# Four ratios with copies and tangents between them, and the fourth adjacency scaled ahead of the differences

### What does this kernel compute?

```python
# layer 1: x_i, x_j of the same graph, c = 1
att = sigmoid(left[:, :, None] + right[:, None, :] + att_b) * adj
sub = mobius_add(-p1, p2)                    # for all pairs i, j
x_local = 2 / lam * arctanh(clip(norm(sub))) * sub / norm(sub)
support_t = einsum('bij,bijd->bid', att, x_local)
x = expmap(x, support_t)
# layer 3, four times (weights folded with wu beforehand)
src = nodes @ ws + bs; dst = nodes @ wd + bd
src_agg = einsum('bjv,bij->biv', src, l2norm(adj, 2))
dst_agg = einsum('bjv,bji->biv', dst, l2norm(adj, 1))
nodes = tanh(concat([src_agg, nodes @ wn + bn, dst_agg]) @ wu + bu)
```

### What does the change do?

Only the stretch with both layer 1 and layer 3 changes. ScalarE's order becomes item 0 (copies, tangents), copies of item 1, ratio 0, tangents 1, ratio 1, copies 2, ratio 2, tangents 2, ratio 3, copies 3, the four weight scales, tangents 3, and then the table load; before, it was the four ratios, items 0 to 2, the four scales, copies 3, the table load, and tangents 3 only behind the next load. VectorE scales the fourth adjacency right behind the third, ahead of the four differences; before, it came behind them. GpSimd splits item 0 and the fourth adjacency ahead of the four totals, item 1 behind total 1 and item 2 behind total 3. The number of operations is the same, and TensorE's list is untouched.

```diff
--- before.py
+++ after.py
@@ -697,17 +697,22 @@
                     split_adjacency(1)
                     if l1:
                         split_adjacency(2)
+                        split_items(range(1))
+                        split_adjacency(3)
                 if l1:
                     for b in range(GB):
                         pool.wait_ge(sem["diff_ready"], a * GB + b + 1)
                         nc.gpsimd.tensor_tensor(pair[:, b, 0], pair[:, b, 0], pair[:, b, 1], ALU.add).then_inc(sem["total_ready"], 1)
+                        if l3 and b in (1, 3):
+                            split_items(range(1 + b // 2, 2 + b // 2))
                 if l1 and not l3:
                     for b in range(GB):
                         pool.wait_ge(sem["coef_ready"], a * GB + b + 1)
                         nc.gpsimd.tensor_tensor(gate[:, b], pair[:, b, 0], gate[:, b], ALU.mult).then_inc(sem["weight_ready"], 1)
-                if l3:
-                    if not l1:
-                        split_adjacency(2)
+                if l3 and l1:
+                    split_items(range(3, NORM_ITEM))
+                elif l3:
+                    split_adjacency(2)
                     split_items(range(1))
                     split_adjacency(3)
                     split_items(range(1, NORM_ITEM))
@@ -1009,11 +1014,9 @@
                     act.wait_ge(sem["gate_made"], a * GB + b + 1)
                     nc.scalar.activation(gate[:, b], bank_a[:, b % 2], ACT.Sigmoid).then_inc(sem["sigmoid_ready"], 1)
 
-                def lengths():
-
-                    for b in range(GB):
-                        act.wait_ge(sem["diff_ready"], a * GB + b + 1)
-                        nc.scalar.activation(diff[:, b], diff[:, b], ACT.Exp, scale=0.5).then_inc(sem["s_ready"], 1)
+                def length(b):
+                    act.wait_ge(sem["diff_ready"], a * GB + b + 1)
+                    nc.scalar.activation(diff[:, b], diff[:, b], ACT.Exp, scale=0.5).then_inc(sem["s_ready"], 1)
 
                 def weight_scales():
 
@@ -1121,18 +1124,30 @@
                     act.wait_ge(sem["gated"], a * GB + GB)
                     layer0_keep_adjT(z_, 0)
                     layer0_keep_adjT(z_, 1)
-                if l1:
-                    lengths()
+                if l1 and not l3:
+                    for b in range(GB):
+                        length(b)
                 if l0:
                     layer0_scaled(z_)
                     layer0_keep_adjT(z_, 2)
                     layer0_keep_adjT(z_, 3)
-                if l3:
+                if l3 and l1:
+                    keep_items(range(1))
+                    keep_copies(1)
+                    length(0)
+                    keep_f(g, 1)
+                    length(1)
+                    keep_copies(2)
+                    length(2)
+                    keep_f(g, 2)
+                    length(3)
+                    keep_copies(3)
+                elif l3:
                     keep_items(range(3))
                 if l1:
                     weight_scales()
                 if l1 and l3:
-                    keep_copies(3)
+                    keep_f(g, 3)
                     act.preload_act_table_set(LN_EXP_TABLES)
                 if l1:
                     artanh_logarithms()
@@ -1151,7 +1166,6 @@
                 if l1:
                     act.preload_act_table_set(GELU_TABLES)
                 if l1 and l3:
-                    keep_f(g, 3)
                     keep_f(g, 4)
                     keep_items(range(5, TANH_ITEM))
                 elif l3:
@@ -1851,6 +1865,7 @@
                     scale_adjacency(1)
                     clamps(3)
                     scale_adjacency(2)
+                    scale_adjacency(3)
                 else:
                     for i in range(2):
                         dve.wait_ge(sem["h3_kept"], g * 2 + i + 1)
@@ -1866,9 +1881,7 @@
                 if l1:
                     for b in range(GB):
                         differences(b)
-                    if l3:
-                        scale_adjacency(3)
-                    else:
+                    if not l3:
                         owners(a)
                     for b in range(GB):
                         clip(b)
```

### What does the profiler show before the change?

The page is one execution under the profiler, slowest core; times in us unless marked ns, Lnnn a source line. Parts: engine busy times, 40 slices in busy tenths (PEclk is TensorE's granted clock), DMA queues, the critical chain, the costliest instruction groups (busy, mean ns, idle before and its releaser), DMA issues.

```text
span 480.9 us, 8736 instructions; the slowest of 8 cores (471.1 to 480.9 us)
## 1 busy us (share of the span) xinstructions
PE 368.9 (77%) x2867; PEld 321.7 (67%) x2867; DVE 358.3 (75%) x1216; ACT 273.1 (57%) x734; POOL 201.1 (42%) x177
## 2 busy tenths in 40 slices
PE   1624176479697899795874969999789986699997
PEld 1424122368695799685443869998579975589996
DVE  3849868968998899788999699976898746852111
ACT  4632096599306784445865765435687539666431
POOL 6104105540542797541497212212399643682110
PEclk9975555679689899897787979999999998599999
DMA  7996000000101120000000000003422000000001
GB/s 138 40 240 155 26 0 1 0 0 8 46 0 63 50 67 24 8 2 0 1 1 0 2 0 2 1 2 101 149 66 67 3 5 1 1 1 2 1 0 45
DMA packets 20875, 15.86 MB, mean 33 GB/s; under 512 B 3984, under 2 KB 17936, under 8 KB 20816
## 3 DMA queue, kind: packets, MB, share of 16 engines
q1 hardware_dynamic: 20816, 15.16, 13.9%
HBM read 13.97 MB, written 1.18 MB: 32 GB/s over the span
## 4 chain that ended last, share of the span: by engine, by line
PE 46%; DVE 27%; ACT 8%; DVEq 5%; issue 5%; DMA 4%; SPq 3%; POOL 2%; ACTq 0%
PE n_bank_d L2034 6%; PE n_bank_b L2011 4%; PE n_bank_d L2243 4%; PE n_bank_d L2244 4%; PE n_bank_d L2242 4%; PE n_bank_c L2011 3%; DMA all_W<-in_L_gnn_W 3%; PE n_bank_c L2244 2%; PE n_bank_c L2243 2%; PE n_bank_c L2242 2%; DVE n_bank_a L1450 2%; PE n_bank_a L2058 2%; PE n_bank_d L2041 2%; PE n_bank_b L2021 1%; PE n_bank_b L2372 1%
## 5 line engine op out<-in xcount | busy, mean ns | idle before, releaser
L563 POOL TENSOR_TENSOR v_prstd<-v_pvar,all_neg_half 128x8 f32<-128x8 f32 x22 | 39.6, 1800 | 45.3 <-DVE v_pvar L1446 45.3
L657 POOL TENSOR_TENSOR v_fT_low<-v_fT_whole,v_fT 128x256 fp32r<-128x256 f32 (+1 forms) x26 | 21.6, 832 | 66.9 <-ACT v_fT L837 66.7
L1864 DVE TENSOR_TENSOR v_sd_low<-v_sd_whole,v_sd 128x512 fp32r<-128x512 f32 x16 | 14.0, 880 | 37.8 <-ACT v_sd L822 37.7
L557 POOL TENSOR_TENSOR v_diag<-v_value,all_ident 128x512 f32<-128x512 f32 x40 | 41.3, 1050 | 1.6 <-PE n_bank_d L2041 1.6
L2034 PE MATMUL n_bank_d<-v_diag,v_msg 128*128 128x128 f32 x320 | 39.8, 278 | 0.0
L2242 PE MATMUL n_bank_c<-all_l_w,v_fT 128*128 128x256 f32 x112 | 39.3, 351 | 0.0
L891 ACT ACTIVATE v_msg<-n_bank_a 128x512 f32<-128x512 f32 x44 | 24.8, 591 | 24.9 <-PE n_bank_a L2058 21.2
L2034 PEld LDWEIGHTS n_bank_d<-v_diag,v_msg 128*128 128x128 f32 x320 | 37.6, 192 | 0.4
L2244 PE MATMUL n_bank_c<-all_l_w,v_fT_low 128*128 128x256 f32 x112 | 32.6, 291 | 0.0
L2243 PE MATMUL n_bank_c<-v_l_w_low,v_fT 128*128 128x256 f32 x112 | 32.5, 290 | 0.0
L1450 DVE SCALAR_TENSOR_TENSOR n_bank_a<-n_bank_b,v_prstd,all_bc_L_gnn_g 128x128 f32<-128x128 f32 x96 | 26.0, 350 | 5.0 <-POOL v_prstd L563 3.8
(11 more groups left out here) (388 smaller groups left out, 1289.4 us busy)
## 6 DMA issues: line engine op xcount, KB each, us to landing
v_spread<-slot_rows SPq DMA_DIRECT2D x20, 256.0 KB, 3.2
v_adj<-in_adj SPq DMA_DIRECT2D x8, 256.0 KB, 6.8
v_adj_l<-in_adj SPq DMA_DIRECT2D x8, 256.0 KB, 3.8
v_ring<-in_x SPq DMA_DIRECT2D x2, 512.0 KB, 10.0
out_x<-v_xout SPq DMA_DIRECT2D x8, 128.0 KB, 2.1
v_wu<-in_L_gnn_wu SPq DMA_DIRECT2D x4, 192.0 KB, 3.1
v_spread<-over_rows SPq DMA_DIRECT2D x2, 256.0 KB, 3.2
all_W<-in_L_gnn_W SPq DMA_DIRECT2D x2, 128.0 KB, 12.6
```

The source lines that it names most:

```text
L557: nc.gpsimd.tensor_tensor(diag[step % 2][:, some], value[:, some, rank:rank + 1].broadcast_to((P, HALF, D)), ident[:].rearrange("p (a d) - ...
L563: nc.gpsimd.tensor_tensor(prstd[:, step % 2], pvar[:], minus_half, ALU.pow).then_inc(sem["prstd_ready"], 1)
L657: return nc.gpsimd.tensor_tensor(low, whole, high, ALU.subtract)
```

### How long did it take before?

| | before |
|---|---|
| median of 3 runs, us | 480.93 (480.83 to 482.85) |
| profiled execution, its own time, us | 482.67 |
| its span, slowest core (0), us | 480.9 |
| spans of the 8 cores, us | 471.1 to 480.9 |
| busy: TensorE, VectorE, ScalarE, GpSimd | 77%, 75%, 57%, 42% |
| chain that ended last: TensorE, VectorE, ScalarE | 46%, 27%, 8% |
| one tangent of an item on ScalarE (L836), ns | 474 |

### What did the forecast say?

ScalarE was taken to bound the middle stretch up to `support`, which would start near 276.2 us against 281.36. That 5.1 us, less some 0.4 for collisions, gave 476.2 us, range 474.8 to 478.7.

### What happened to the run time?

Faster: a run takes 0.87% less time than it did.

| | before | after |
|---|---|---|
| median, us | 480.93 (5 runs, 480.24 to 482.85) | 476.78 (5 runs, 475.23 to 477.58) |
| ratio, 95% interval | | 0.9913 (0.9884 to 0.9942) |
| spans of the 8 cores in the profiled execution, us | 471.1 to 480.9, mean 475.5 | 471.1 to 475.4, mean 473.0 |
| busy: TensorE, VectorE, ScalarE, GpSimd | 77%, 75%, 57%, 42% | 77%, 75%, 57%, 43% |
| chain that ended last: TensorE, VectorE, ScalarE | 46%, 27%, 8% | 51%, 28%, 5% |

The slowest core was core 0 before and core 5 after, so two pages must not be laid side by side row by row. Core 0 came to the stretch 5.8 us later in the profile before than in the one after (the copy of the slot loop's sums, L1066, at 211.72 us, after it L1069 at 205.87), ahead of anything that changed.

A forecast was written before the change was run, and what follows sets the result against it.

The forecast's parts named there:

- ScalarE's part of the mechanism: Middle stretch: ScalarE idles about 1 us before each ratio and starts items 0 to 2 only after the last; interleaving removes this.
- the gain in the stretch between the loops: Third adjacency to `support`: 5.1 us saved, with `support` starting near 276.2 us against 281.36.
- ScalarE's schedule: ScalarE, middle stretch: scales reached near 266.2 us, ended near 268.4 against 273.3, table load near 269.2 against 274.32.
- the end of the scales: ScalarE's four weight scales end when GpSimd's last total is there, near 268.4 us, against 273.3 before.
- `support` as far behind the table load as before: End of the middle stretch: table load near 269.2 us, `support` near 276.2, against 274.32 and 281.36 before.
- the end: Behind `support`, TensorE work in a row: the 5.1 us reaches the kernel's end nearly whole, less some 0.4 for collisions.
- The way to the other side: ScalarE waits for late differences, TensorE's copies queue, contention lengthens differences and totals by half: 483.5 us; chance of slower 0.05.

### Why was the prediction right or wrong?

The kernel was predicted at 476.2 us (474.8 to 478.7) and measured at 476.78, ratio 0.9913 (0.9884 to 0.9942). The direction and ScalarE's part of the mechanism held. One step did not: the gain in the stretch between the loops was sized 5.1 us and measured 3.5, as the forecast had no term for VectorE's own work there.

**Main cause of the outcome.** From the scaling of the third adjacency to `support` (the attention sums on TensorE that end the stretch) the kernel took 29.46 us before and 25.98 after, mean of 8 cores. ScalarE used to make the four ratios at the pace of VectorE's differences, idle 1 us ahead of each, while TensorE stood 6.54 us for a copy; only behind the last ratio did it take the copies and tangents of the items, round trip by round trip. Now they lie in those gaps, and the stretch is as long as VectorE's work in a row.

A part of the gain came through TensorE's clock, which the forecast did not mention. Before, behind the wait of 6.54 us, the granted clock was 0.50 (1.2 of 2.4 GHz) and TensorE's round for item 0 took 4.73 us, the next one at 0.99 took 2.95; in the changed kernel the clock stayed at 1.00 in all rounds of the stretch. By these rows some 1.8 of the 5.0 us that ScalarE gained are the clock; that is an estimate, as the clock was not varied apart.

**Which of the three parts is needed.** ScalarE's new order alone took 28.87 us in the stretch and 481.64 us in all, not to be told from the 481.83 of the kernel before beside it. VectorE's move alone made the stretch 31.43 us. Both together, with GpSimd's list of before, took 30.49 us; the three together take 25.98. So GpSimd's part is shown to be needed: its early split of item 0 lets TensorE go on to item 4 and so keeps ScalarE fed. That VectorE's early scaling is needed, since it frees the PSUM bank that item 1's result goes to, is read from the source and from one wait (5.50 us of ScalarE with the new order alone, ended when the norms in that bank had been read). GpSimd's part alone, and ScalarE's with GpSimd's, were not run.

**Right: ScalarE's schedule.** The weight scales were forecast 13.9 us after the third adjacency and started at 14.02; their end was forecast at 16.1 and came at 16.2; the table load at 16.9 and 16.94. ScalarE was indeed done 5.03 us earlier (last logarithm at 22.51 us instead of 27.54). The reason given for the end of the scales was another one, though: the forecast let the last total set it, but the last total was ready at 15.2 us, ahead of the last scale, and the four scales ran in a row (2.18 us, before 2.19). What held up their start was a copy that waited 0.62 us for TensorE, which had waited 1.82 us for GpSimd's split of item 1. That the end came out to 0.1 us is in part luck.

**Wrong: `support` as far behind the table load as before.** The forecast kept the 7.0 us from the load to `support` (281.36 - 274.32) and so carried ScalarE's whole gain over to `support`, 23.9 us after the third adjacency; it came at 25.98, 9.0 us behind the load. VectorE's own work in the stretch was taken as something that merely follows ScalarE, at no cost of its own. But already in the kernel before it came to 24.8 us on every core once its waits for ScalarE are taken off (29.02 - 3.86 - 0.35 on core 0), more than the 23.9 that were forecast. In the changed kernel the clips also came to lie beside GpSimd's totals, where the four took 4.69 us and not the 2.52 of before. VectorE ran without a gap from the third adjacency on and reached the log differences only 22.75 us after it, 0.24 us behind the end of ScalarE's last logarithm; `support` came 3.47 us after that logarithm, against 1.48 before. So 2.0 us of the 5.0 were given back on VectorE. The run with the totals moved from GpSimd to VectorE confirms it: one clip took 0.41 us in place of 0.95 to 1.52, and the stretch fell from 25.98 to 24.05 us, although VectorE had four more additions to make.

The Trainium skill, page "SBUF — State Buffer", section "Who interferes with whom", states that VectorE and GpSimd share one pair of ports to SBUF, that an operation of VectorE with two inputs in SBUF, or a copy, cast or scalar operation in its two-port mode, contends with GpSimd, and that whoever comes first holds the pair while the other "fully blocks". The trace agrees in size: a clip alone takes 0.41 us, and up to 1.52 beside an addition of GpSimd that takes about 1.46 (2.91 for two). That the ports are the cause, and that the clips ran in the two-port mode, was not tested apart from the timing.

**Right by less than it looks: the end.** The forecast let 4.7 of 5.1 us reach the end. The stretch gave 3.5 us and the median fell by 4.15. The stages behind `support` hold nothing of the gain back by their work: 46.51 and 46.61 us to the index copy, 83.55 and 83.81 us after the second slot loop. The rest is scatter: the second slot loop took 68.5 to 70.8 us on the cores before and 69.0 to 71.5 after, and the metric is the slowest core. Mean spans fell by 2.5 us, the slowest core's by 5.5. The closeness of 476.2 to 476.78 is thus partly luck; the interval of the ratio, 2.8 to 5.6 us, has 3.5 and 4.7 in it.

**The way to the other side** (late differences queue TensorE's copies behind them, 483.5 us; its own numbers, scales 2.35 us late, give 483.3) did not happen with all three parts in place. The nearest to it is the kernel with GpSimd's list left as it was: the stretch grew to 30.49 us, while the time, 482.80 us, is not told apart from the 481.83 of the kernel before beside it. The forecast had put the danger on contention, and what held ScalarE up there was the order of GpSimd's list, 6.9 us in one wait.

### What carries over to other kernels?

When work is moved into an engine's gaps, follow every semaphore that this work needs to its producer's list: here ScalarE's new order brought nothing measurable in the whole time without the other engines' lists, and each of the three partial versions measured was no faster than the kernel left alone. When a chain through one engine is shortened, re-price the engine that runs next to it up to the same end point (its time there less its waits, here 24.8 us), with its durations as they are beside the neighbour that it will now overlap, not its best ones. And compare stages from a fixed point inside the run, as cores reach the stretch several microseconds apart.

### What did the runs show of the hardware?

A scalar operation of VectorE on 128x512 f32 in SBUF took 0.41 us alone and 0.95 to 1.52 us beside GpSimd's additions of the same size; a difference of two such tiles took 0.68 and up to 1.77 us. The clips, with one input tile, were thus hit harder, 3.7 times at most, than the differences with two, 2.6 times. GpSimd lost less: its additions took 1.46 to 1.74 us each beside these, and 1.25 beside VectorE's owner comparisons, which read PSUM (the last total of the first group in the changed kernel, at 87.49 us). Giving GpSimd's work to VectorE, the busier engine, therefore shortened VectorE's own stretch.

The durations also became steadier. Before, the stretch took 30.1 us on the two cores whose granted TensorE clock in it was 0.83 and 29.0 to 29.5 us on the six with 0.86 or 0.87. In the changed kernel the clock was 0.91 to 0.96, and the stretch took 25.98 or 25.99 us on all of them: with VectorE running without a gap, TensorE's clock no longer shows in it.
